# Reordering a transformer layer's TensorE stream: split-format matmuls in one place per period, transposes of the row maxima in the full-precision group

### Which function is being tuned?

```python
# x is (16, 512, 128): 16 batches of 512 tokens; 16 query heads and 4 key/value heads of 64
q = rope(lora_proj(x, Wq, qA, qB)); k = rope(lora_proj(x, Wk, kA, kB)); v = lora_proj(x, Wv, vA, vB)
attn = softmax(einsum('bhqd,bhkd->bhqk', q, k) * HD ** -0.5)
out  = einsum('bhqk,bhkd->bhqd', attn, v)
y    = lora_proj(out, Wo, oA, oB)
x = x + layernorm(y)
x = x + layernorm(moe(layernorm(x)))
```

### What does the change do?

Four things change. The output projection (`project`) moves from behind `scores` to in front of it, beside `proj`. The second spread of a period moves from behind `scores` to the end of the period (side 4), and its scaling on VectorE to the start of the next. The transposes of the maxima move from between `scores_t` and `scores` of period 4g-1 (side 1) to behind `attend` and the row sums of period 4g-2 (side 3), with two buffers for the result. One turn in three moves from the end of its period (4k+2) to between `scores` and `attend` of the next (side 2), so that period 4k+3 holds two turns (or a turn and the x transposes). `o_hi` has two buffers instead of three.

```diff
-    o_hi = sb("o_hi", [P, 3, S], F32R)
+    o_hi = sb("o_hi", [P, 2, S], F32R)
-    max_rows = sb("max_rows", [P, S], F32R)
+    max_rows = sb("max_rows", [P, 2, S], F32R)
...
-    TURN_AT = [r + 1 for r in PROJ_AT[:-1]] + [PERIODS]
+    TURN_AT = [((r + 1, 3), (r + 2, 2), (r + 1, 3))[r % 4] for r in PROJ_AT[:-1]] + [(PERIODS, 3)]
...
-    prep_jobs = {(4 * g - 1, 1): ("max", g, 0) for g in range(ALL // 4)}
+    prep_jobs = {(4 * g - 2, 3): ("max", g, 0) for g in range(1, ALL // 4)}
...
-        prep_jobs[first - 1, 2] = ("x", c, 0)
+        prep_jobs[first - 1, 3] = ("x", c, 0)
...
-            prep_jobs[first + TURN_AT[n], 2] = ("turn", c, n)
+            prep_jobs[first + TURN_AT[n][0], TURN_AT[n][1]] = ("turn", c, n)
...
     # ScalarE, slot
+                if kind == "max":
+                    copy_max(c)
...
                 exp(2 * t)
                 exp(2 * t + 1)
-                kind, g, n = job_at(t, 1)
-                if kind == "max":
-                    copy_max(g)
+                kind, c, n = job_at(t, 2)
+                if kind == "turn":
+                    stack_hi(c, n)
...
     # VectorE, slot
+                if b > 0 and spread_at(r - 1, 4) is not None:
+                    scale_out(b - 1, spread_at(r - 1, 4))
...
                     maxima(2 * (t + AHEAD) + 1)
-                if b > 0 and spread_at(r, 2) is not None:
-                    scale_out(b - 1, spread_at(r, 2))
+                kind, c, n = job_at(t, 2)
+                if kind == "turn":
+                    stack_lo(c, n)
...
     # TensorE, slot
                 prepare(t, 1)
+                if b > 0 and O_PROJ <= r < O_PROJ + PAIRS:
+                    project(b - 1, r - O_PROJ)
                 if t + AHEAD < ALL:
                     scores(2 * (t + AHEAD))
                     scores(2 * (t + AHEAD) + 1)
-                if b > 0 and spread_at(r, 2) is not None:
-                    spread_inverse(b - 1, spread_at(r, 2))
-                if b > 0 and O_PROJ <= r < O_PROJ + PAIRS:
-                    project(b - 1, r - O_PROJ)
+                prepare(t, 2)
                 if t > 0:
                     attend(t - 1)
                 if t % 2 == 0 and t > 0:
                     row_sums(t // 2 - 1)
-                prepare(t, 2)
+                prepare(t, 3)
                 if b > 0 and r == Y_COPY:
                     turn_y(b - 1)
+                if b > 0 and spread_at(r, 4) is not None:
+                    spread_inverse(b - 1, spread_at(r, 4))
```

More of the change, by code:

```diff
@@ L327, in layer_program @@
     PROJ_AT = [r for r in range(PERIODS - 1) if r % 4 != 3]
-    TURN_AT = [r + 1 for r in PROJ_AT[:-1]] + [PERIODS]
-    TURN_MAX = (3, 7, 11, 15)
+    TURN_AT = [((r + 1, 3), (r + 2, 2), (r + 1, 3))[r % 4] for r in PROJ_AT[:-1]] + [(PERIODS, 3)]
     assert len(PROJ_AT) == PROJ
@@ L335, in layer_program @@
         first_jobs.append(("turn", n))
-    prep_jobs = {(4 * g - 1, 1): ("max", g, 0) for g in range(ALL // 4)}
+    prep_jobs = {(4 * g - 2, 3): ("max", g, 0) for g in range(1, ALL // 4)}
     for c in range(1, NB):
         first = (c - 1) * PERIODS
-        prep_jobs[first - 1, 2] = ("x", c, 0)
+        prep_jobs[first - 1, 3] = ("x", c, 0)
         for n in range(PROJ):
             prep_jobs[first + PROJ_AT[n], 1] = ("proj", c, n)
-            prep_jobs[first + TURN_AT[n], 2] = ("turn", c, n)
+            prep_jobs[first + TURN_AT[n][0], TURN_AT[n][1]] = ("turn", c, n)
     prep_order = sorted(prep_jobs)
-    assert len(prep_order) == ALL // 4 + (NB - 1) * (1 + 2 * PROJ)
+    assert len(prep_order) == ALL // 4 - 1 + (NB - 1) * (1 + 2 * PROJ)
     counted = [(0,) + job for job in first_jobs] + [(c, kind, n) for kind, c, n in (prep_jobs[at] for at in prep_order) if kind != "max"]
@@ L371, in spread_at @@
     def spread_at(r, side):
-        pair = 2 * (r - SPREAD) + side - 1
+        pair = 2 * (r - SPREAD) + (side == 4)
         return pair if 0 <= pair < PAIRS else None
@@ L570, in out_low @@
                 pool.wait_ge(projected, n - 1)
-            nc.gpsimd.tensor_tensor(o_lo[:, n % 2, :], o_t[:, n % O_RING, :], o_hi[:, n % 3, :].bitcast(F32),
+            nc.gpsimd.tensor_tensor(o_lo[:, n % 2, :], o_t[:, n % O_RING, :], o_hi[:, n % 2, :].bitcast(F32),
                                     ALU.subtract).then_inc(o_low, 1)
@@ L656, in copy_max @@
             act.wait_ge(max_turned, g + 1)
-            nc.scalar.activation(max_rows[:], ps_prep[:], ACT.Copy).then_inc(max_ready, 1)
+            nc.scalar.activation(max_rows[:, g % 2, :], ps_prep[:], ACT.Copy).then_inc(max_ready, 1)
         def copy_out(n):
@@ L671, in out_hi @@
             act.wait_ge(scaled, n + 1)
-            if n >= 3:
-                act.wait_ge(projected, n - 2)
-            nc.scalar.activation(o_hi[:, n % 3, :], o_t[:, n % O_RING, :], ACT.Copy).then_inc(o_high, 1)
+            if n >= 2:
+                act.wait_ge(projected, n - 1)
+            nc.scalar.activation(o_hi[:, n % 2, :], o_t[:, n % O_RING, :], ACT.Copy).then_inc(o_high, 1)
         def copy_y(a):
@@ L721, in slot @@
                 t = b * PERIODS + r
-                kind, c, n = job_at(t - 1, 2)
+                kind, c, n = job_at(t - 1, 3)
                 if kind == "turn":
@@ L1223, in scores @@
             b, pair, qt = c // PERIODS, c % PERIODS // 2, 2 * (c % 2) + i
[L1224 to L1227, removed]
+            if pair % (PAIRS // 2) == 0:
+                pe.wait_ge(stacked, b * PROJ + TT + (TT if pair else 0) + qt + 1)
             if ahead:
@@ L1263, in scores_t @@
             for j, rows in enumerate(halves):
-                last = mm(ps_pair[i][:, j, :], sel_max[rows, pair % GP, :], max_rows[rows, :], start=False, stop=True)
+                last = mm(ps_pair[i][:, j, :], sel_max[rows, pair % GP, :], max_rows[rows, t // 4 % 2, :], start=False, stop=True)
             last.then_inc(st_done, 1)
@@ L1312, in project @@
             pe.wait_ge(o_low, n + 1)
-            mm(ps_post[:], wo_hi[:, pair, :], o_hi[:, n % 3, :], start=(pair == 0), stop=False)
-            mm(ps_post[:], wo_lo[:, pair, :], o_hi[:, n % 3, :], start=False, stop=False)
+            mm(ps_post[:], wo_hi[:, pair, :], o_hi[:, n % 2, :], start=(pair == 0), stop=False)
+            mm(ps_post[:], wo_lo[:, pair, :], o_hi[:, n % 2, :], start=False, stop=False)
             mm(ps_post[:], wo_hi[:, pair, :], o_lo[:, n % 2, :], start=False, stop=(pair == PAIRS - 1)).then_inc(projected, 1)
```

### What does the profiler show before the change?

How to read it: one execution, slowest core, us unless ns; L and a number is a source line. 1 busy time by engine, 2 the same in 40 slices (tenths; PEclk the granted TensorE clock), 3 DMA queues, 4 the chain that set the end, 5 groups by cost and what they waited for, 6 DMA issues and landing times.

```text
span 2615.8 us, 36034 instructions
## 1 busy us (share of the span) xinstructions
PE 2424.2 (93%) x13182; PEld 1404.9 (54%) x13182; DVE 1695.9 (65%) x2851; ACT 1273.1 (49%) x1803; POOL 1837.8 (70%) x1350
## 2 busy tenths in 40 slices
PE   7899999999999999999999999999978888888988
PEld 4445454544445454544545454444456766666666
DVE  4666657576666657566665757566867667676765
ACT  1344444444444444444444444444446767676666
POOL 2577776868677676767777686777756666676767
PEclk7899999999999999999999999999989999999999
DMA  1000000000000000000000000001000000000000
GB/s 55 5 9 1 13 1 13 1 13 6 8 13 1 13 1 13 1 13 13 1 13 1 13 1 13 9 1 52 18 21 21 13 25 13 25 13 25 17 17 21
DMA packets 59419, 34.20 MB, mean 13 GB/s; under 512 B 4022, under 2 KB 58340, under 8 KB 58988
## 3 DMA queue, kind: packets, MB, share of 16 engines
q1 hardware_dynamic: 57452, 30.55, 4.1%
q10 hardware_dynamic: 1792, 1.36, 0.2%
HBM read 23.51 MB, written 8.39 MB: 12 GB/s over the span
## 4 chain that ended last, share of the span: by engine, by line
PE 64%; POOL 14%; issue 9%; DVE 9%; ACT 4%; POOLq 0%; DMA 0%; DVEq 0%; SPq 0%; ACTq 0%
PE ps_out L1276 17%; POOL gated_lo L578 13%; PE ps_pair L1235 6%; PE ps_pair L1258 5%; PE ps_prep L1217 4%; PE ps_pair L1264 4%; PE ps_pair L1260 4%; PE ps_pair L1262 4%; ACT probs L653 3%; DVE neg_max L885 3%; PE ps_prep L1210 3%; PE ps_sum L1288 2%; PE ps_post L1313 2%; PE ps_post L1303 2%; PE ps_prep L1212 2%
## 5 line engine op out<-in xcount | busy, mean ns | idle before, releaser
L885 DVE TENSOR_REDUCE neg_max<-ps_pair 128x2 f32<-128x1024 f32 x512 | 601.4, 1218 | 74.0 <-PE ps_pair L1235 73.9
L653 ACT ACTIVATE probs<-ps_pair 128x1024 f32<-128x1024 f32 x512 | 501.8, 1027 | 201.7 <-PE ps_pair L1264 199.7
L578 POOL TENSOR_TENSOR gated_lo<-gated,gated_hi 128x512 fp32r<-128x512 f32 x320 | 421.2, 1331 | 208.7 <-ACT gated_hi L706 168.6
L1276 PE MATMUL ps_out<-probs,v_sb 128*64 128x512 f32 x2048 | 507.6, 617 | 0.0
L561 POOL TENSOR_TENSOR probs_sum<-probs_sum,probs 128x1024 f32<-128x1024 f32 x128 | 304.7, 2381 | 205.2 <-ACT probs L653 205.2
L557 POOL TENSOR_TENSOR probs_sum<-probs 128x1024 f32<-128x1024 f32 x128 | 303.8, 2373 | 175.0 <-ACT probs L653 173.5
L564 POOL TENSOR_TENSOR probs_sum<-probs_sum,probs 128x1024 f32<-128x1024 f32 x128 | 302.9, 2366 | 18.9 <-POOL probs_sum L561 0.9
L855 DVE TENSOR_TENSOR rope_c<-ps_prep,cos_sb 128x256 f32<-128x256 f32 (+1 forms) x180 | 108.5, 603 | 268.3 <-PE ps_prep L1212 268.0
L663 ACT ACTIVATE o_t<-ps_out 128x512 f32<-128x512 f32 x128 | 76.5, 598 | 394.0 <-PE ps_out L1276 394.0
L1276 PEld LDWEIGHTS ps_out<-probs,v_sb 128*64 128x64 f32 x2048 | 127.0, 139 | 230.8 <-issue 222.3
L1258 PE MATMUL ps_pair<-q_block,k_pair 64*128 64x512 f32 x1024 | 230.5, 446 | 8.3 <-DVE neg_max L885 8.3
(11 more groups left out here) (201 smaller groups left out, 4532.2 us busy)
## 6 DMA issues: line engine op xcount, KB each, us to landing
x_in<-in_L_attn_x_dram SPq DMA_DIRECT2D x16, 256.0 KB, 3.2
x_again<-in_L_attn_x_dram SPq DMA_DIRECT2D x16, 256.0 KB, 3.5
x_after_attention<-y_t SPq DMA_DIRECT2D x16, 256.0 KB, 2.4
x_in<-x_after_attention SPq DMA_DIRECT2D x16, 256.0 KB, 2.9
xe_again<-x_after_attention SPq DMA_DIRECT2D x16, 256.0 KB, 3.2
out_dram<-out_sb SPq DMA_DIRECT2D x16, 256.0 KB, 2.3
sel_raw<-const_sel_dram SPq DMA_DIRECT2D x1, 1024.0 KB, 7.4
spread_raw<-const_spread_dram SPq DMA_DIRECT2D x1, 1024.0 KB, 7.2
```

The source lines that it names most:

```text
L578: nc.gpsimd.tensor_tensor(gated_lo[:, c % RING, :], gated[:, c % RING, :], gated_hi[:, c % RING, :].bitcast(F32), ALU.subtract).then_inc(g ...
L653: nc.scalar.activation(probs[:, s % 4, :, :], ps_pair[s % 2][:], ACT.Exp).then_inc(exp_done, 1)
L885: nc.vector.reduce_max(neg_max[:, group % 2, qt, pair % GP:P:HD], ps_pair[i][:], AX_X, negate=True).then_inc(max_done, 1)
L1276: last = mm(ps_out[HD * j:HD * j + HD, :], v_sb[b % 2][:, kt, kv * HD:(kv + 1) * HD], probs[:, s % 4, j, :], start=(kt == 0), stop=(kt == ...
```

### How long did it take before?

| what | before |
|---|---|
| median of 3 runs | 2615.67 us |
| profiled execution: its own time, its span | 2617.59 us, 2615.8 us |
| PE busy | 2424.2 us (93%) |
| POOL busy | 1837.8 us (70%) |
| DVE busy | 1695.9 us (65%) |
| ACT busy | 1273.1 us (49%) |
| chain that ended last | PE 64%, POOL 14%, issue 9%, DVE 9%, ACT 4% |

### What did the forecast say?

TensorE's stream was taken to set the attention period's length. Gains and losses summed to 0.35 us lost per middle batch, 5 over 14 batches; the first batch loses about 4, the last gains about 4: 2621 us, range 2600 to 2640.

### What happened to the run time?

New time over old: 0.9966, so close to no change.

The changed kernel takes 2606.02 us (median of 9 runs, 2605.3 to 2610.68) against 2615.67 us for the kernel before (9 runs): ratio 0.9966, 95% interval 0.9955 to 0.9976. It is 9.65 us faster, where 5 us slower was expected. The profiled executions have spans of 2604.2 and 2615.8 us.

A forecast was written before the change was run, and what follows sets the result against it.

The forecast's parts named there:

- an earlier x split: Middle batch: splitting x earlier may return 0.3 us.
- The joined groups: Output projection directly behind the projection costs 0.65 to 0.70 us, not 0.90: about 0.25 saved in six periods, 1.5 per middle batch.
- The floor under the maxima: Periods 3 and 15 keep 3.68 us from transposed scores to attention; the moved transposes cost 0.5 elsewhere: 1.0 lost per batch.
- new waits: Periods 14 and 2: 0.5 us lost in 14, where the maxima's transposes need both reductions, and about 0.35 in 2.
- gain (0.4): Periods 7 and 11: the output projection fills the hole the maxima's transposes leave, about 0.4 us gained each, 0.8 together.
- new wait (0.35): Periods 7 and 11: the second turn waits for the first turn's low part on VectorE, about 0.35 us each, 0.7 together.
- the moved spreads and later low parts of the output: Middle batch: moving the spreads and making the output's low parts later costs some 0.4 us.
- The last batch: The last batch hides its output projections: about 4 us gained.
- The first batch: The first batch has only losses: about 4 us.

### Why was the prediction wrong?

The forecast was 5 us slower; the kernel became 9.65 us faster. The main cause is a wait of TensorE at the start of each batch, which the change ended without aiming at it. Attention takes a batch in 16 periods. In period 0 of the kernel before, TensorE idled 1.76 us behind a residual addition on VectorE that GpSimd held up, and mostly ran slow after it; in the changed kernel the wait is gone. The step of the forecast that failed is its term for this place: it credited period 0 with 0.3 us, "an earlier x split", and period 0 gave 3.26 in a typical batch (10.90 to 7.64 us) and 40 us over the kernel. All that the change did elsewhere cost about 28 us. The trace of the kernel before had the wait in plain view: TensorE idle for 1.76 us until VectorE's low part of the split x, with the residual addition at 2.51 us just ahead of it. It was not followed back. That the time lies inside the forecast's range, 2600 to 2640 us, is luck: what put it there was in none of its terms.

- **What held period 0.** In the kernel before, the residual adds two SBUF tensors on VectorE while GpSimd adds probabilities, and ends 0.55 us after GpSimd does. With one of its operands in PSUM and nothing else moved, the residual took 0.69 us under the same GpSimd addition, and the kernel took 2572.1 us instead of 2616.1. With the residual merely issued behind the split of x the kernel took 2572.92 us. That cause is shown.
- **Why the change ended it.** GpSimd's additions of period 15 stand behind a small job that needs the statistics of the output (for its layer norm), and VectorE took these behind the low part of a turn, the transpose of rotated heads. The change put the transposes of the row maxima in that turn's place, so the statistics come 1.14 us earlier in the period, and it made period 15 longer by 0.59: 1.72 us more room for a wait of 1.76. With the moves of the maxima's transposes and the turns alone, period 0 fell to 7.65 us. With the statistics taken ahead of the turn's low part in the kernel before, the wait fell to 0.98 us and the time to 2593.66 us.
- **The slow clock was not in the sum.** Behind the wait of 1.76 us TensorE ran at a granted clock of 0.50 (1.2 GHz) for about 3 us, and period 0 lost 1.5 us more. It did so in 11 of the 13 batches that have the wait. With the output projection alone moved, the wait was 1.77 us and the clock stayed at 1.00 in 11 of 13. So a shorter wait is not needed to keep the clock; what decides it stays open.
- **The joined groups: right.** The forecast had 0.25 us for each period in which the output projection follows the projection; periods 8, 9, 12 and 13 gave 0.24 to 0.26.
- **The floor under the maxima: right.** The forecast had it that the scores can't end until the exponentials have read their tiles, so that periods 3 and 15 don't get shorter when the maxima's transposes leave them, and the transposes cost 0.5 us each elsewhere; new waits of 0.5 in period 14 and 0.35 in period 2 came on top. These four periods were to lose 1.85 us and lost 1.97: 0.48, 0.59, 0.62 and 0.28 in periods 3, 15, 14 and 2. The floor shows in period 15 of the changed kernel, on PE:

```profile
988.04 0.51 PE L1260 MATMUL ps_pair<-q_block,k_pair 64*128 64x512 f32 x2
...
991.29 0.51 PE L1237 MATMUL ps_pair<-k_pair,q_block 64*128 64x512 f32 x2 [0.42 <-ACT probs L652]
991.73 0.66 PE L1221 MATMUL ps_prep<-ident,rope_c 128*128 128x128 f32 x4
992.32 1.94 PE L1278 MATMUL ps_out<-probs,v_sb 128*64 128x512 f32 x8
```

What follows the scores still starts 3.69 us after the transposed scores (in this period of the kernel before, attention started 3.68 after them), and now it is a moved turn, which puts attention 0.59 later. In periods 7 and 11, gain (0.4) and new wait (0.35) were to cancel, and did (0.06 and 0.07 longer). With the moves of the maxima's transposes and the turns alone the kernel was slower than before, 2630.08 against 2618.39 us, in spite of the shorter period 0.

- **Periods 6 and 10: mis-sized.** The output projection now comes before GpSimd has made its low part. The forecast saved 0.25 us in each of the two periods and put 0.4 a batch on "the moved spreads and later low parts of the output". The two came out 0.44 and 0.15 us longer, so what was to cost 0.4 a batch cost 1.09 there. With the residual late, the output projection early and its low part made before GpSimd's rotation, they took 7.33 and 7.32 us instead of 7.83 and 7.74. The timeline of the changed kernel in period 6:

```profile
925.39 1.29 POOL L570 TENSOR_TENSOR o_lo<-o_t,o_hi 128x512 fp32r<-128x512 f32 x1
...
926.82 0.47 PE L1315 MATMUL ps_post<-o_hi,wo_hi 128*128 128x512 f32 x1 [0.47 <-POOL o_lo L570]
```

- **The last batch: wrong.** It was to gain 4 us by hidden output projections and lost 1.4. Periods 7, 9 and 12 did become 0.9 to 1.0 us shorter, but period 6 became 3.1 longer. There the projection waits for the scaling of the last spread, which now comes behind the split of the expert weights on VectorE:

```profile
1834.27 1.47 POOL L570 TENSOR_TENSOR o_lo<-o_t,o_hi 128x512 fp32r<-128x512 f32 x1
...
1834.63 1.66 DVE L1029 TENSOR_TENSOR w_lo<-w_sb,w_hi 128x512 fp32r<-128x512 f32 x1
...
1836.21 0.67 DVE L902 TENSOR_TENSOR o_t<-o_t,ps_post 128x512 f32<-128x512 f32 x1
...
1836.93 0.50 PE L1315 MATMUL ps_post<-o_hi,wo_hi 128*128 128x512 f32 x1 [1.75 <-DVE o_t L902]
```

The split of the weights takes 1.66 us there and ends 0.55 us after GpSimd's subtraction: it is held up as the residual was. The first batch was to lose about 4 us and lost 5.1.

So outside period 0 the forecast had the right sign for a middle batch, and was too kind: a loss of 0.65 us by its terms, 1.49 measured, and most of the difference lies in periods 6 and 10. Of the two halves of the change only the output projection pays: alone it gave 2578.23 us, 38 less, of which 14 came from period 0, where the clock mostly stayed up. With the maxima left where they were, the residual behind the split of x, the output projection early and its low part made before GpSimd's rotation, the kernel takes 2536.48 us.

### What carries over to other kernels?

Before a reordering is priced group by group, follow every TensorE wait of the old trace back to its first cause: here one wait per batch, outside the reordered code, was worth 43 us, and the change touched it by accident. An instruction that takes 2.5 us where its like takes 0.7 is waiting for something; see which other engine ends with it. A transpose that fills a hole under another engine's work, as the maxima's did under the exponentials, is free where it is; moved to its like it costs its length, here about half a microsecond each time.

### What did the runs show of the hardware?

A VectorE addition of two 128x512 f32 tensors in SBUF ended 0.55 to 0.56 us after the GpSimd addition beside it in three kernels, and so took 2.51, 1.36 or 1.09 us by when it was issued; from PSUM and SBUF it took 0.69. Two operands in SBUF are not slow by themselves. The split of the expert weights subtracts two such 128x512 tensors ten times in the kernel before: four times it took 0.69 us, with no GpSimd subtraction or addition over probabilities under way as it began, and six times 1.65 to 1.72, and these six ended 0.54 to 0.55 us after a GpSimd subtraction that had begun before them.

After the same idle time, 1.76 and 1.77 us, TensorE's granted clock fell to 0.50 in most batches of one kernel and stayed at 1.00 in most of another. Within a kernel most batches follow each other at the same length, 116.2 us in the one and 112.8 in the other, and mostly repeat what the batch before did. Why is not settled by these runs.
